# Exp in two halves with a bank each, first transposes ahead of the constants, and features that wait for their own quadrant of queries

### What is the reference?

```python
# x: (8, 8192, 1024), one sequence of 8192 for each core; H = 16 heads of DH = 64, F = 256 features
def attention(x, Wq, bq, Wk, bk, Wv, bv, Wproj, bproj, wq_feat, wk_feat):
    q = (x @ Wq + bq).reshape(b, n, H, DH)            # k and v alike
    q_prime = exp(einsum('bnhd,df->bnhf', q, wq_feat))
    k_prime = exp(einsum('bnhd,df->bnhf', k, wk_feat))
    k_sum = k_prime.sum(axis=1)
    D_inv = 1.0 / (einsum('bnhf,bhf->bnh', q_prime, k_sum) + 1e-06)
    context = einsum('bnhf,bnhd->bhfd', k_prime, v)
    out = einsum('bnhf,bhfd,bnh->bnhd', q_prime, context, D_inv)
    return out.reshape(b, n, H * DH) @ Wproj + bproj

def ffn(x, Wr, br, W1, b1, W2, b2):                   # one expert for a whole sequence
    top1 = argmax(einsum('bh,he->be', x.mean(axis=1), Wr) + br, axis=-1)
    h = relu(einsum('bnh,bhf->bnf', x, W1[top1]) + b1[top1][:, None, :])
    return einsum('bnf,bfh->bnh', h, W2[top1]) + b2[top1][:, None, :]

x = x + attention(layernorm(x), ...)
x = x + ffn(layernorm(x), ...)
```

### What was edited?

Exp is taken in two halves of 512 columns, each with its own PSUM bank, and the feature product of a half waits for the Exp two halves before. The eight steps of a unit become sixteen, over which the products and the output projection are spread anew. The transposes of the first blocks are issued ahead of the constants, and the first key and value products wait for their quadrant of the weights and not for the combined ones. The weights are loaded by quadrants. The query features wait only for the quadrant that they read.

```diff
-              [(1, 5), (0, 7)], [(1, 7), (0, 4)], [(1, 4), (0, 3)], [(1, 3)]]
-    PLAN_B = [[], [(0, 1), (0, 2)], [], [(0, 6), (0, 5)], [], [(0, 7)], [], [(0, 4), (0, 3)]]
+    PLAN_A = [[(0, 1)], [(1, 1)], [(0, 2)], [(1, 2)], [(0, 6)], [(1, 6)], [(0, 5)], [],
+              [(1, 5)], [(0, 7)], [(1, 7)], [(0, 4)], [(1, 4)], [(0, 3)], [(1, 3)], []]
+    PLAN_B = [[], [], [(0, 1)], [(0, 2)], [], [], [(0, 6)], [(0, 5)],
+              [], [], [(0, 7)], [], [], [], [(0, 4)], [(0, 3)]]
+    PLAN_P = [(0, 0, 4), (0, 4, 8), None, None, (1, 0, 4), (1, 4, 8), None, None,
+              (2, 0, 4), (2, 4, 6), None, (2, 6, 8), (3, 0, 4), (3, 4, 8), None, None]
     T_END = 2 * NG + NH + 4
@@ -280,10 +286,10 @@
     POS = {kj: u for u, kj in enumerate(U1)}
-    def plan(T, i):
...
         sp.dma_start(out=bkc[:], in_=bk_d.rearrange("(c p) -> p c", p=128),
...
                      allow_slow_non_contiguous=True).then_inc(s_bk, 16)
-        ldxA(2)
...
         tpx(0)
         tpx(1)
+        ldxA(2)
         ldxA(3)
+        tpx(2)
         ldxA(4)
-        tpx(2)
+        tpx(3)
         ldxA(5)
-        tpx(3)
         xq_store(0)
...
             if 6 <= T + 6 < NH:
                 ldxA(T + 6)
+            if T == 3:
+                sp.dma_start(out=brep[:], in_=br_d[:, :]).then_inc(s_const, 16)
+                sp.dma_start(out=iotap[:], in_=iota_d[:, :]).then_inc(s_const, 16)
+                sp.dma_start(out=rowc[:], in_=rowc_d[:, :]).then_inc(s_const, 16)
+                sp.dma_start(out=bqc[:], in_=bq_d.rearrange("(c p) -> p c", p=128),
+                             allow_slow_non_contiguous=True).then_inc(s_const, 16)
+                sp.dma_start(out=bvrep, in_=bvr_d[:, :]).then_inc(s_const, 16)
+                sp.dma_start(out=bprep, in_=bpr_d[:, :]).then_inc(s_const, 16)
...
-        def exp(f):
-            act.wait_ge(s_ft, f + 1)
-            if f >= 4:
-                act.wait_ge(s_cx, f - 3)
-            act.activation(qk[f % 4], PF[:, :], AF.Exp).then_inc(s_exp, 1)
+        def apply_y(L, src, q):
+            t = q // 2
+            act.wait_ge(s_nm, L + 1)
+            i_y = act.activation(xn[L % 2][:, q * 512:q * 512 + 512],
+                                 src[:, q * 512:q * 512 + 512],
+                                 AF.Identity, bias=nmr[L % 2][:, t:t + 1],
+                                 scale=rstd[L % 2][:, t:t + 1])
+            if q % 2 == 1:
+                i_y.then_inc(s_ap[L % 2], 1)
+        def exp(hf):
+            f, h = hf // 2, hf % 2
+            act.wait_ge(s_ft, hf + 1)
+            if hf >= 8:
+                act.wait_ge(s_cx, hf - 7)
+            act.activation(qk[f % 4][:, h * 512:h * 512 + 512], PF[:, h * 512:h * 512 + 512],
+                           AF.Exp).then_inc(s_exp, 1)
...
+            for k in range(16):
+                if T < 2 and k == 6:
+                    ln_rstd(2 + 2 * T)
+                if T < 2 and k == 14:
+                    ln_rstd(3 + 2 * T)
+                if 2 <= T < 2 * NG + 2 + NH:
+                    exp(16 * (T - 2) + k)
+                for b, n in plan(T, k):
+                    snap_ab(T, b, n)
...
-                if 2 <= T < 2 * NG + 2 + NH:
-                    exp(8 * (T - 2) + i)
-                for b, n in plan(T, i):
-                    snap_ab(T, b, n)
-                if 2 <= T < NH - 4 and i == 4:
+                        apply_y(L, xB[(L - NH) % 4], k - 4 if k < 8 else k - 6)
+                if 2 <= T < NH - 4 and k == 9:
                     ln_rstd(T + 4)
...
+        def wcombine_q(step):
+            W = WA
...
-            dve.wait_ge(s_in, 16)
+            dve.wait_ge(s_in[0], 16)
+            dve.wait_ge(s_in[1], 16)
             c3 = mark(dve.tensor_tensor(W["s3"], W["11"], W["21"], ALU.subtract))
             dve.wait_ge(s_d, c3)
+            dve.wait_ge(s_in[2], 16)
             c1 = mark(dve.tensor_tensor(W["21"], W["21"], W["22"], ALU.add))
             dve.wait_ge(s_d, c1)
             c2 = mark(dve.tensor_tensor(W["s2"], W["21"], W["11"], ALU.subtract))
             dve.wait_ge(s_d, c2)
+            dve.wait_ge(s_in[3], 16)
             dve.tensor_tensor(W["s4"], W["12"], W["s2"], ALU.subtract).then_inc(s_wc, 1)
...
-        statsA(2, range(4))
+        wcombine(WA, s_wk)
         for step in range(4):
             xcombine(0, step)
-        wcombine(WA, s_wk)
-        ln_nmr(2)
-        statsA(3, range(4))
-        ln_nmr(3)
         dve.wait_ge(s_bk, 16)
...
-                if T == 0 and i == 0:
-                    statsA(4, range(4))
-                if T == 0 and i == 3:
-                    ln_nmr(4)
+                if T == 0 and i == 2:
+                    statsA(2, range(4))
+                if T < 2 and i == 4:
+                    ln_nmr(2 + 2 * T)
+                if T < 2 and i == 5:
+                    statsA(3 + 2 * T, range(4))
+                if T in (1, 2) and i == 0:
+                    ln_nmr(1 + 2 * T)
                 if T == 1 and i == 0:
                     wcombine(WB, s_wv)
-                    statsA(5, range(4))
-                if T == 1 and i == 3:
-                    ln_nmr(5)
-                if T == 2 * NG and i == 1:
-                    wcombine(WA, s_wq)
+                if T == 1 and i == 2:
+                    statsA(4, range(4))
+                if T == 2 * NG - 1 and i >= 6:
+                    wcombine_q(i - 6)
+                if T == 2 * NG and i == 0:
+                    dve.wait_ge(s_const, 16 * N_CONST)
+                if T == 2 * NG and i < 2:
+                    wcombine_q(i + 2)
...
-                for b, n in plan(T, i):
+                if proj and i in (3, 7):
+                    L = NH + u_p
+                    dve.wait_ge(s_res, 4 * u_p + (2 if i == 3 else 4))
+                    for q in ((0, 1) if i == 3 else (2, 3)):
+                        bn(L, xB[u_p % 4], q)
+                    aggr(L, 0 if i == 3 else 1)
...
-                    if proj:
-                        residual(u_p, i // 2)
...
+                if proj and i in (0, 2, 5, 6):
+                    residual(u_p, {0: 0, 2: 1, 5: 2, 6: 3}[i])
...
     def pe_prog(pe):
-        def feat_k(f):
+        def feat_k(hf):
+            f, tt = hf // 2, hf % 2
             g, p, half = f // 16, (f % 16) // 2, f % 2
-            if f % 16 == 0:
+            if hf % 32 == 0:
                 for b in range(2):
                     pe.wait_ge(s_c11[b], 2 * g + 1)
                     pe.wait_ge(s_c12[b], 2 * g + 1)
                     pe.wait_ge(s_c21[b], 2 * g + 1)
                     pe.wait_ge(s_c22[b], 2 * g + 1)
-            if f >= 1:
-                pe.wait_ge(s_exp, f)
-            for tt in range(2):
-                c = half * 256 + tt * 128
-                i_f = pe.matmul(PF[:, tt * 512:tt * 512 + 512], KT[g % 2][:, p, c:c + 128],
-                                wkf[:, :], start=True, stop=True)
-            i_f.then_inc(s_ft, 1)
-        def context(f):
+            if hf >= 2:
+                pe.wait_ge(s_exp, hf - 1)
+            c = half * 256 + tt * 128
+            pe.matmul(PF[:, tt * 512:tt * 512 + 512], KT[g % 2][:, p, c:c + 128],
...
+        def context(hf):
+            f, tt = hf // 2, hf % 2
...
-            if half == 0 and P >= 2:
+            if half == 0 and tt == 0 and P >= 2:
                 pe.wait_ge(s_cev, P - 1)
-            pe.wait_ge(s_exp, f + 1)
-            for tt in range(2):
-                for par in range(2):
-                    for c in range(2):
-                        o = (P % 2) * 512 + (par * 2 + c) * 65
...
+            pe.wait_ge(s_exp, hf + 1)
+            for par in range(2):
+                for c in range(2):
+                    o = (P % 2) * 512 + (par * 2 + c) * 65
+                    w = tt * 512 + par * 256 + c * 128
+                    i_c = pe.matmul(PA[:, o:o + 65], qk[f % 4][:, w:w + 128],
+                                    V[g % 2][:, 2 * half + tt, 2 * p + par, :],
+                                    start=(half + tt + par + c == 0),
+                                    stop=(half == 1 and tt == 1),
+                                    skip_group_check=True)
             i_c.then_inc(s_cx, 1)
...
-        def feat_q(f):
+        def feat_q(hf):
+            f, par = hf // 2, hf % 2
             u, p = (f - FB) // 8, f % 8
             g = u // 2
-            if p == 0 and u % 2 == 0:
-                pe.wait_ge(s_c11[0], 2 * NG + 2 * g + 2)
-                pe.wait_ge(s_c12[0], 2 * NG + 2 * g + 2)
-                pe.wait_ge(s_c21[0], 2 * NG + 2 * g + 2)
-                pe.wait_ge(s_c22[0], 2 * NG + 2 * g + 2)
+            if p % 2 == 0 and par == 0:
+                if u % 2 == 0:
+                    s_rdy = s_c11[0] if p < 4 else s_c21[0]
+                else:
+                    s_rdy = s_c12[0] if p < 4 else s_c22[0]
+                pe.wait_ge(s_rdy, 2 * NG + 2 * g + (1 if p % 4 == 0 else 2))
             if f == FB:
                 pe.wait_ge(s_pconst, 32)
-            pe.wait_ge(s_exp, f)
```

(149 more changed lines are left out.)

40 lines of the change are left out of this document (9 added, 31 removed).

### Where does the old version spend its time?

One profiled execution on the slowest core, in us unless ns is written; L12 is line 12 of the kernel. 1 busy time (PEld: TensorE's weight loads), 2 busy tenths in 40 slices (PEclk: granted clock), 3 DMA queues, 4 the chain that ended last, 5 costly groups with the idle time before them and its releaser, 6 DMA issues.

```text
span 2997.1 us, 54601 instructions; the slowest of 8 cores (2985.8 to 2997.2 us)
## 1 busy us (share of the span) xinstructions
PE 2751.0 (92%) x18322; PEld 1524.1 (51%) x18322; DVE 1535.0 (51%) x3097; ACT 1142.2 (38%) x1541; POOL 546.6 (18%) x298
## 2 busy tenths in 40 slices
PE   1999999987888888885999999999969999999999
PEld 1566666656666666652444444444424444444444
DVE  3665666544555655555565554555543333333333
ACT  1566666655555555552444444444410000000000
POOL 1111111002444344343100000000011112221111
PEclk9999999999999999998999999999989999999999
DMA  9655555364767777758835334444655555554443
GB/s 196 163 135 135 134 135 134 93 131 124 201 177 195 191 185 191 193 162 170 175 93 140 100 101 117 113 120 109 154 154 179 179 181 176 177 174 169 169 169 126
DMA packets 346267, 458.42 MB, mean 153 GB/s; under 512 B 210176, under 2 KB 275984, under 8 KB 333712
## 3 DMA queue, kind: packets, MB, share of 16 engines
q1 hardware_dynamic: 327552, 395.41, 47.2%
q0 software_dynamic: 9232, 25.97, 5.7%
q10 hardware_dynamic: 9216, 33.56, 2.8%
HBM read 249.64 MB, written 180.36 MB: 143 GB/s over the span
## 4 chain that ended last, share of the span: by engine, by line
PE 79%; DVE 6%; ACT 5%; issue 4%; DMA 3%; SPq 1%; POOL 0%; DVEq 0%; ACTq 0%; POOLq 0%
PE pc L1228 20%; PE pc L1267 11%; PE pc L1275 11%; PE pc L1167 9%; PE pc L1159 6%; PE pc L1185 6%; ACT arena L500 4%; PE pf L1055 4%; PE pa L1275 4%; PE pa L1228 3%; PE pf L1097 3%; DMA hscr<-arena 2%; DVE bnst L619 1%; PE pa L1117 1%; PE pa L1076 1%
## 5 line engine op out<-in xcount | busy, mean ns | idle before, releaser
L1228 PE MATMUL pc<-arena 128*128 128x512 bf16 x3072 | 688.5, 380 | 19.6 <-DVE arena L916 14.8
L500 ACT ACTIVATE arena<-pf 128x1024 bf16<-128x1024 f32 x512 | 524.2, 1024 | 360.9 <-PE pf L1097 196.6
L1228 PEld LDWEIGHTS pc<-arena 128*128 128x128 bf16 x3072 | 301.1, 98 | 386.0 <-issue 27.6
L1167 PE MATMUL pc<-arena 128*128 128x256 bf16 x3584 | 435.7, 274 | 64.5 <-DVE arena L649 63.5
L1167 PEld LDWEIGHTS pc<-arena 128*128 128x128 bf16 x3584 | 351.4, 98 | 135.2 <-issue 68.3
L1267 PE MATMUL pc<-arena 128*128 128x512 bf16 x1536 | 343.5, 380 | 17.1 <-DVE arena L960 16.1
L1007 DVE SCALAR_TENSOR_TENSOR arena<-pc,arena 128x512 f32<-128x512 f32 x192 | 132.8, 692 | 433.5 <-PE pc L1267 268.0
L1275 PE MATMUL pc<-arena 128*128 128x512 bf16 x1536 | 342.4, 379 | 2.2 <-DMA arena<-w,idxw 1.8
L922 DVE SCALAR_TENSOR_TENSOR arena<-pc,arena 128x512 bf16<-128x512 f32 x256 | 176.9, 691 | 250.9 <-ACT arena L586 158.2
L1409 POOL TENSOR_TENSOR arena<-arena,ctxT 128x1024 f32<-128x1024 f32 x64 | 149.8, 2360 | 612.6 <-DMA arena<-x1scr 612.6
L1267 PEld LDWEIGHTS pc<-arena 128*128 128x128 bf16 x1536 | 150.5, 98 | 199.9 <-issue 19.9
(11 more groups left out here) (96 smaller groups left out, 2756.8 us busy)
## 6 DMA issues: line engine op xcount, KB each, us to landing
arena<-x SPq DMA_DIRECT2D x64, 1024.0 KB, 7.5
hscr<-arena SPq DMA_DIRECT2D x128, 512.0 KB, 3.0
arena<-hscr SPq DMA_DIRECT2D x64, 1024.0 KB, 5.7
x1scr<-arena SPq DMA_DIRECT2D x32, 1024.0 KB, 5.0
arena<-x1scr SPq DMA_DIRECT2D x32, 1024.0 KB, 9.4
out<-arena ACTq DMA_DIRECT2D x64, 512.0 KB, 4.8
xqscr<-arena SPq DMA_DIRECT2D x16, 1792.0 KB, 8.6
arena<-xqscr SPq DMA_DIRECT2D x16, 1792.0 KB, 11.4
```

The lines of the kernel that those rows point to most:

```text
L500: act.activation(qk[f % 4], PF[:, :], AF.Exp).then_inc(s_exp, 1)
L1167: i_m = pe.matmul(bank[:, jj * 256:(jj + 1) * 256], wt[:, dc, c:c + 128], xt[:, dc, :], start=(first and dc == 0 and jj == 0), stop=(dc == ...
L1228: i_m = pe.matmul(bank, wt[:, dc, :], mv[:, dc, :], start=(first and dc == 0), stop=(dc == 3), skip_group_check=True)
```

### What were the times without the change?

| what | value |
|---|---|
| device time, median of 3 | 3000.2 us (2998.02 to 3000.22) |
| profiled execution: its time | 2998.93 us |
| profiled execution: span of the slowest core | 2997.2 us (cores 2985.8 to 2997.2) |
| TensorE busy | 2733.9 us (91%) |
| VectorE busy | 1534.6 us (51%) |
| ScalarE busy | 1141.3 us (38%), 4 to 6 tenths in most slices of the first 1.3 ms |
| TensorE busy in 80 to 1120 us | 946.7 us of 1040 |
| TensorE busy in the first 80 us | 15.0 us |
| Exp of a feature, 128x1024 | 1023 ns, x512 |
| ScalarE copy of 128x512 (a snapshot) | 0.60 us |
| wk, 2 MB: issue to landing | 22.3 us |

### Faster or slower?

New time over old: 0.9527, so faster.

The changed kernel takes 2858.8 us (median; 2857.53 at the lowest) against 2999.11 us before: ratio 0.9527, 95% interval 0.9513 to 0.954, 140 us less. That is outside the forecast range, on the good side, and twice the forecast gain of 70 us.

What follows compares the result with a forecast made beforehand. TensorE was taken to bound the attention part, leaving only its stops: 24 (start) + 40 (Exp) + 10 (query chain) + 4 (combined weights) = 78 us at best, 70 after contention, hence 2930 us, range 2900 to 2968.

Steps and rivals of the forecast that it cites:

- The halves: Attention features: with Exp halves in two banks, a product waits for the Exp one step before; 40 of 62 us gained.
- TensorE sets the pace: Attention part, first 1.3 ms: TensorE is busy nearly throughout; only stops at the start and small waits can be gained.
- The start: First transposes and products: first product 21 us earlier at about 36 us, second unit 6.9 less 4; 24 us in all.
- The step that failed: TensorE's small waits: 40 of 62 us for Exp, 10 of 20.6 for the query chain gained; 20.1 us quotient wait stays.
- The query weights by quadrants: Query projections: TensorE's other wait for combined weights, 4 us, goes when the query weights are loaded by quadrants.
- The other side: Attention part: second Exp delays ScalarE's snapshots, 64 projection units wait 1.5 us more each, 96 us, giving 3072 us; slower 0.06.

### Why was the prediction right in its direction and wrong in its size and its main cause?

The kernel went from 2999.1 to 2858.8 us, 140 us less, where 70 us were forecast. The main cause of the gain is the order of the second normalization in the units with the output projection, together with features that wait for one quadrant of the queries: those moves alone, put into the kernel before, gave 77 us, and the stretch went from 641.4 to 572.5 us. The halves of Exp, which the forecast took for the cause, are worth 28 us: with Exp whole again the changed kernel took 2886.5 us. The first Exp comes 21 us earlier. Some 15 us are not assigned: 9 us in the output-projection units and 6 us just ahead of them. (Units 2 to 33 hold the features of the keys, 34 to 65 those of the queries, and from unit 36 the output projection runs beside them.)

- That TensorE sets the pace and only its stops are to be had: right. Its busy time in the output-projection units (36 to 65) stayed near 555 us while the stretch lost 77.6 us.
- The start, forecast at 24 us less with the first product at 36 us: near in sum, by two misses that cancel. The first product came at 30.3 us and not at 57.2, 27 us earlier where 21 were forecast; the second unit then lost 6 us where a gain of 3 was forecast (it waits 3.9 us for the value weights and 5.2 us for a chain of VectorE), so that the first Exp came 20.8 us earlier. Of the cause the forecast had the wrong share: it put the 13 us by which the transposes were late on the loads of constants, and with the constants ahead again in the changed kernel the first Exp comes only 4.5 us later. The rest must come from what else changed there: the third block of x and the value weights no longer ahead of the transposes, and the first products, which need no combined weights; those were not tried singly.
- The step that failed: of 62 us of waits for Exp it counted 40 and of 20.6 us for the quadrants 10, since part was to move to the wait for the quotient (20.1 us), "which the change leaves in place". The change does not leave it in place. It puts the quotient ahead of the residual on VectorE, and moves the statistics ahead of the chains, the logarithm behind Exp. The diff shows this, and the forecast did not price it. Over the whole span the three waits came to 118.5 us before (40.5 + 24.2, 22.0, 31.8 us) and are 9.5 us after (3.9 + 3.0, 0, 2.6 us), where 50 us of gain were counted; only the wait of the attention product for Exp grew, from 1.2 to 6.1 us.
- Behind that failed step lies a reading of the rows: "features wait for Exp" was taken for "Exp is too long". In the output-projection units the wait came once in a unit of eight Exps (29 times in 30 units) and was up to 2.1 us long, with an Exp of 1.02 us. ScalarE itself waited 97.7 us there, 29 times, for the statistics of VectorE, ahead of the first Exp of the unit. Taking Exp and the snapshots (ScalarE's copies of products) ahead of that wait in each step, and nothing else, took 35 us from the kernel before (2967.1 us) and the waits of the features for Exp from 31.2 us to nothing. The Trainium skill, Perfetto Trace Analysis, section Per-engine timelines, says that the queues of ScalarE, VectorE and GpSimd are strictly first in, first out; the trace of the kernel before agrees: one such Exp had its input at about 956.4 us and began at 958.92 us, behind the logarithm that waited 3.41 us.
- The halves: forecast as the lever for all features. They carry units 2 to 35 only, where a step with one small product (1.7 us of TensorE's work in the step looked at) is shorter than the round of a feature through a whole Exp (1.9 us): units 2 to 31 take 549.6 us before, 549.5 us with Exp whole in the changed kernel, and 528.7 us with halves. In the output-projection units the changed kernel takes 563.8 us with halves and 563.1 us without. The Trainium skill, on the same page, section Optimizing Scalar/DVE Operations, says that where ScalarE is not saturated but causes bubbles on other engines, breaking up instructions may let work be completed sooner; here it did so in one stretch (20.8 us) and not in the other (0.7 us the other way).
- The query weights by quadrants, forecast at 4 us: units 32 to 35 lost 19.9 us in all, 10.5 us of them by the halves (67.7 us with Exp whole) and 3.4 us by the order. The other 6 us would fit the quadrant loads and the wait of 4.3 us for the combined weights; that part was not tried alone.
- The other side, that the second Exp would push the snapshots late: it did not come about. ScalarE is busy 76 us more (1141.3 to 1217.6 us), and TensorE's longest wait for a snapshot is 0.9 us. For Exp alone the forecast put some 80 us, where its own figures (0.18 us, 512 times) give 92; measured are 79 us (523.7 to 602.7 us).

The parts do not add up by themselves. In the changed kernel the old order on ScalarE and VectorE costs 55 us and the wait for four quadrants 57 us, although the new order and the quadrant waits together gave 77 us in the kernel before. With the statistics ahead of the last chain of the queries on VectorE, features that wait for all quadrants stop 3.3 us in every second unit (45.7 us in all) where they stopped 1.4 us before, and behind some of these stops the granted clock fell to 0.50, in the one looked at for about 7 us: the one core that kept 1.00 took 609.3 us for the stretch, the slowest, at 0.98, 617.8 us.

### What carries over to other kernels?

When a wait for an engine comes once in a unit though the engine's work comes eight times, the length of the work is hardly the cause: look at what that engine itself waited for just ahead of it, in its own list of waits. An instruction of low urgency that needs late data (a logarithm of a variance, a residual) goes behind the one that the bounding engine waits for, in every queue that carries both; and where a move delays another result, its reader is first made to wait for just the part it reads. Before a wait is said to stay, the diff is to be read for the order of instructions on the engine that ends it.

### What did the runs show of the hardware?

Exp of 128x1024 from PSUM takes 1023 ns and of 128x512 takes 597 ns: by these durations a split costs 171 ns, by ScalarE's busy time for Exp (523.7 to 602.7 us) 154 ns. In the first 40 us of the kernel before, with the DMA engines busy throughout (share 1.04), landing did not go by size: a load of 4 KB of constants took 24.0 us from issue to landing, one of 0.5 KB 21.6 us and one of 520 KB 25.1 us. The issue of a 512 KB load held the queue of SyncE for 13.3 us, those of the small loads for 1.2 to 4.1 us. In the kernel that waits for all quadrants, behind a stop of TensorE of 3.26 us the granted clock fell from 1.00 to 0.50 (1.2 GHz) for about 7 us and came back; in the kernel before one shorter fall stands behind the longest stop of the stretch, 2.13 us (0.79 on average over 1262 to 1270 us). Other stops of the same length were followed by no fall, so these runs give no rule.
